# Norm, gate and choice of experts as one pipelined block in chunks of five node blocks

**Trace summary.** How to read it: one execution, slowest core, us unless ns; L and a number is a source line. 1 busy time by engine, 2 the same in 40 slices (tenths; PEclk the granted TensorE clock), 3 DMA queues, 4 the chain that set the end, 5 groups by cost and what they waited for, 6 DMA issues and landing times. The chain is left out here.

```text
span 3672.8 us, 36239 instructions
## 1 busy us (share of the span) xinstructions
PE 1901.4 (52%) x10027; PEld 1450.0 (39%) x10027; DVE 1666.4 (45%) x3631; ACT 800.7 (22%) x2302; POOL 2052.4 (56%) x2054
## 2 busy tenths in 40 slices
PE   3460004900003630000359999478888787259995
PEld 3230003400002310000259999445555453249995
DVE  4334444343335543333840000468888886442123
ACT  2113431100000200000213333224444443111110
POOL 2777775777776777776402222057777774313331
PEclk9555556555556655555659999779999998569997
DMA  4666665576664476666131223357667664224434
GB/s 116 200 211 204 203 202 173 182 230 208 203 203 161 145 249 205 210 203 202 38 133 48 70 94 105 87 174 217 204 206 210 208 193 151 79 101 156 129 98 131
DMA packets 260177, 600.51 MB, mean 164 GB/s; under 512 B 54528, under 2 KB 147037, under 8 KB 259663
## 3 DMA queue, kind: packets, MB, share of 16 engines
q0 software_dynamic: 94688, 260.18, 24.7%
q1 hardware_dynamic: 140348, 313.51, 23.7%
q10 hardware_dynamic: 25011, 25.36, 2.9%
HBM read 341.66 MB, written 258.21 MB: 163 GB/s over the span
## 5 line engine op out<-in xcount | busy, mean ns | idle before, releaser
L1297 POOL DMA_INDIRECT sb_layer_state<-dram_table,sb_src_at x1176 | 1149.6, 978 | 438.7 <-issue 438.1
L1335 DVE SCALAR_TENSOR_TENSOR sb_layer_state<-sb_layer_state,sb_keep_neg 128x256 f32<-128x256 f32 x1173 | 570.3, 486 | 918.4 <-DMA sb_layer_state<-dram_table,sb_src_at 841.7
L1688 POOL DMA_INDIRECT sb_att_at_src<-dram_head_table,sb_tile_src x416 | 488.7, 1175 | 256.4 <-issue 200.0
L2369 PEld LDWEIGHTS ps_L_ffn_h<-sb_new,sb_L_ffn_w_in 128*128 128x128 f32 x3840 | 451.8, 194 | 9.7 <-issue 1.9
L2369 PE MATMUL ps_L_ffn_h<-sb_new,sb_L_ffn_w_in 128*128 128x128 f32 x3840 | 453.0, 277 | 2.4 <-ACT sb_new L2413 2.4
L1434 PE MATMUL ps_layer_y<-sb_ident,sb_layer_state 128*128 128x128 f32 x6 | 2.1, 446 | 837.6 <-DVE sb_layer_state L1335 837.6
L2519 POOL DMA_INDIRECT dram_L_ffn_rows_out<-sb_new,sb_L_ffn_place x120 | 118.1, 984 | 493.5 <-DVE sb_new L2466 282.3
L1434 PEld LDWEIGHTS ps_layer_y<-sb_ident,sb_layer_state 128*128 128x128 f32 x6 | 0.9, 205 | 838.6 <-DVE sb_layer_state L1335 838.6
L2381 PE MATMUL ps_L_ffn_o<-sb_L_ffn_w_out,sb_new 128*128 128x256 f32 x1408 | 323.4, 379 | 0.0
L2381 PEld LDWEIGHTS ps_L_ffn_o<-sb_L_ffn_w_out,sb_new 128*128 128x128 f32 x1408 | 258.3, 190 | 30.3
L1736 PE MATMUL ps_att_h<-sb_att_rows,sb_att_spread 128*128 x832 | 262.3, 441 | 0.2 <-DVE sb_att_prod L1895 0.2
(11 more groups left out here) (393 smaller groups left out, 3006.2 us busy)
## 6 DMA issues: line engine op xcount, KB each, us to landing
dram_states<-sb_layer_state SPq DMA_DIRECT2D x165, 896.0 KB, 4.4
dram_head_states<-sb_cur SPq DMA_DIRECT2D x52, 1088.0 KB, 5.5
sb_L_ffn_w_in<-in_L_ffn_w_dram SPq DMA_DIRECT2D x38, 512.0 KB
sb_layer_state<-dram_table,sb_src_at POOLq DMA_INDIRECT x1176, 3.1
sb_att_nodes<-dram_tile_nodes SPq DMA_DIRECT2D x52, 256.0 KB, 6.7
sb_L_ffn_w_in<-in_L_ffn_W_dram SPq DMA_DIRECT2D x11, 1024.0 KB
sb_L_ffn_w_out<-in_L_ffn_W_dram SPq DMA_DIRECT2D x11, 1024.0 KB
sb_L_ffn_w_out<-in_L_ffn_w_dram SPq DMA_DIRECT2D x19, 512.0 KB
```

The source lines that it names most:

```text
L1297: pool.indirect_dma_start(out=state[:, c % U, :], out_offset=None, in_=table, in_offset=bass.IndirectOffsetOnAxis(ap=g.src_at[:, c:c + 1], ...
L1335: dve.scalar_tensor_tensor(out=state[:, c % U, :], in0=state[:, (c - 1) % U, :], scalar=g.keep_neg[:, c:c + 1], in1=state[:, c % U, :], op ...
L1688: pool.indirect_dma_start(out=at_src[:, t % SLOTS, :], out_offset=None, in_=table, in_offset=bass.IndirectOffsetOnAxis(ap=g.tile_src[:, t: ...
L2369: last = pe.matmul(ps_h[:, s, (j * HC + c) * P:(j * HC + c + 1) * P], w_in[:, k, j, half, c * P:(c + 1) * P], row_t[:, s, half * P:(half + ...
```

**Timings so far.**

| what | value |
|---|---|
| time, median of 3 runs | 3681.65 us (3675.99 to 3690.79) |
| time of the profiled execution | 3674.62 us |
| its span | 3672.8 us |
| first mixture: first statistics to first use of the best experts (L2131) | 1819.70 to 1872.69 us |
| second mixture: the same | 3174.86 to 3228.50 us |
| busy over the span: PE, DVE, ACT, POOL | 52%, 45%, 22%, 56% |

**Task.**

```
x = x + _L0_ffn_ref(_layernorm(x)[None], Wg, bg, W1, b1, W2, b2)[0]

gate_logits = xf @ Wg + bg                       # xf: the normed x, 3125 x 256
top_w, top_i = jax.lax.top_k(gate_logits, 2)
top_w = jax.nn.softmax(top_w, axis=-1)
...
for e in range(E):
    h = gelu(xf @ W1[e] + b1[e])
    out = out + w_dense[:, e:e + 1] * (h @ W2[e] + b2[e])
```

**Modification.**

`gate` takes the place of `normalise`, `dense` and the first part of `route` in both mixtures. VectorE works in chunks of five blocks, in the order: statistics of chunk 0; then for each i the statistics of chunk i + 1, the norm of chunk i, and the bias, the best values and their indices of chunk i - 1. All 25 blocks are normed by VectorE; ScalarE takes the square roots and the copies out of PSUM. The bias is added while VectorE takes the logits from PSUM. The normed table is stored in five DMAs, one a chunk. `route` begins with the difference of the two best logits.

```diff
@@ -1488,7 +1488,7 @@
 
 
 @staged
-def dense(g, name, x, weights, width, out, table=None, relu_bias=None, x_table=None):
+def dense(g, name, x, weights, width, out, table=None, relu_bias=None):
 
 
     nc = g.nc
@@ -1557,12 +1557,6 @@
                         sp.wait_ge(finished if relu_bias is not None else taken, b + R)
                         sp.dma_start(table_v[:, b:b + R, :], out[:, b:b + R, :]).then_inc(stored, 16)
                     sp.wait_ge(stored, 16 * (NB // R))
-
-            if x_table is not None:
-                @block.sync
-                def _(sp):
-                    sp.dma_start(x_table.rearrange("(p b) f -> p b f", p=P), x[:]).then_inc(stored, 16)
-                    sp.wait_ge(stored, 16)
 
 
 @staged
@@ -2076,7 +2070,130 @@
 
 
 @staged
-def route(g, m, logits, biases):
+def gate(g, m, x):
+
+    nc, n, X = g.nc, m.name, m.experts
+    R, BANKS = 5, 3
+    CHUNKS = NB // R
+    weights, biases = g.w[n], g.wide[n]
+    sem = lambda k: g.sem(n + "_gate_" + k)
+    m.best, m.which = g.sb(n + "_best", [P, NB, 8], ctx=m.ctx), g.sb(n + "_which", [P, NB, 8], U32, m.ctx)
+    stats_done, own, var_ready, std_ready, rstd_ready, normed = (sem("stats"), sem("chain"), sem("var"), sem("std"),
+                                                                 sem("rstd"), sem("normed"))
+    turned, copied, multiplied, taken, maxed, stored = (sem("turned"), sem("copied"), sem("multiplied"), sem("taken"),
+                                                        sem("maxed"), sem("stored"))
+    with ExitStack() as ctx:
+        sb = lambda k, s, d=F32: g.sb(n + "_gate_" + k, s, d, ctx)
+        var, std, rstd = sb("var", [P, NB]), sb("std", [P, NB]), sb("rstd", [P, NB])
+        logits, x_t = sb("logits", [P, NB, X]), sb("x_t", [P, BANKS, D])
+        ps_t = g.ps(n + "_gate_t", [P, BANKS, 512], ctx=ctx)
+        ps_y = g.ps(n + "_gate_y", [P, BANKS, 512], ctx=ctx)
+        with nc.Block() as block:
+            @block.vector
+            def _(dve):
+                def statistics(i):
+                    for b in range(R * i, R * (i + 1)):
+                        dve.bn_stats(g.stats[:, b, :], x[:, b, :]).then_inc(stats_done, 1)
+                    for b in range(R * i, R * (i + 1)):
+                        dve.wait_ge(stats_done, b + 1)
+                        dve.bn_aggr(g.moments[:, b, :], g.stats[:, b, :]).then_inc(own, 1)
+                    cols = slice(R * i, R * (i + 1))
+                    dve.wait_ge(own, R * (i + 1))
+                    dve.tensor_scalar(var[:, cols], g.moments[:, cols, 1], EPS, None, ALU.add).then_inc(var_ready, 1)
+
+                def centre(i):
+                    cols = slice(R * i, R * (i + 1))
+                    dve.wait_ge(std_ready, i + 1)
+                    dve.reciprocal(rstd[:, cols], std[:, cols]).then_inc(rstd_ready, 1)
+                    dve.wait_ge(rstd_ready, i + 1)
+                    for b in range(R * i, R * (i + 1)):
+                        dve.tensor_scalar(g.cur[:, b, :], x[:, b, :], g.moments[:, b, 0:1], rstd[:, b:b + 1],
+                                          ALU.subtract, ALU.mult).then_inc(normed, 1)
+
+                def choose(i):
+                    for b in range(R * i, R * (i + 1)):
+                        dve.wait_ge(multiplied, b + 1)
+                        dve.tensor_tensor(logits[:, b, :], ps_y[:, b % BANKS, 0:X], biases[:], ALU.add).then_inc(taken, 1)
+                        if b >= 1:
+                            best_of(b - 1)
+                        if b >= 2:
+                            place_of(b - 2)
+
+                def best_of(b):
+                    dve.wait_ge(taken, b + 1)
+                    dve.max(m.best[:, b, :], logits[:, b, :]).then_inc(maxed, 1)
+
+                def place_of(b):
+                    dve.wait_ge(maxed, b + 1)
+                    dve.max_index(m.which[:, b, :], m.best[:, b, :], logits[:, b, :])
+
+                statistics(0)
+                for i in range(CHUNKS + 1):
+                    if i + 1 < CHUNKS:
+                        statistics(i + 1)
+                    if i < CHUNKS:
+                        centre(i)
+                    if i >= 1:
+                        choose(i - 1)
+                best_of(NB - 1)
+                place_of(NB - 2)
+                place_of(NB - 1)
+
+            @block.scalar
+            def _(act):
+                def root(i):
+                    cols = slice(R * i, R * (i + 1))
+                    act.wait_ge(var_ready, i + 1)
+                    act.activation(std[:, cols], var[:, cols], ACT.Sqrt).then_inc(std_ready, 1)
+
+                root(0)
+                for i in range(CHUNKS):
+                    for b in range(R * i, R * (i + 1)):
+                        if b % R == 1 and i + 1 < CHUNKS:
+                            root(i + 1)
+                        act.wait_ge(turned, b + 1)
+
+                        if b >= BANKS:
+                            act.wait_ge(multiplied, b - BANKS + 1)
+                        act.copy(x_t[:, b % BANKS, :], ps_t[:, b % BANKS, 0:D]).then_inc(copied, 1)
+
+            @block.tensor
+            def _(pe):
+                def turn(b):
+                    pe.wait_ge(normed, b + 1)
+
+                    if b >= BANKS:
+                        pe.wait_ge(copied, b - BANKS + 1)
+                    for j in range(2):
+                        end = pe.transpose(ps_t[:, b % BANKS, j * P:(j + 1) * P], g.cur[:, b, j * P:(j + 1) * P], g.ident[:])
+                    end.then_inc(turned, 1)
+
+                turn(0)
+                turn(1)
+                for b in range(NB):
+                    if b + 2 < NB:
+                        turn(b + 2)
+                    pe.wait_ge(copied, b + 1)
+
+                    if b >= BANKS:
+                        pe.wait_ge(taken, b - BANKS + 1)
+                    for j in range(2):
+                        end = pe.matmul(ps_y[:, b % BANKS, 0:X], x_t[:, b % BANKS, j * P:(j + 1) * P], weights[:, j, :],
+                                        start=(j == 0), stop=(j == 1))
+                    end.then_inc(multiplied, 1)
+
+            @block.sync
+            def _(sp):
+                table_v = m.x_table.rearrange("(p b) f -> p b f", p=P)
+                for b in range(0, NB, R):
+                    sp.wait_ge(normed, b + R)
+                    sp.dma_start(table_v[:, b:b + R, :], g.cur[:, b:b + R, :]).then_inc(stored, 16)
+                sp.wait_ge(stored, 16 * (NB // R))
+
+@staged
+def route(g, m, biases):
 
 
 
@@ -2099,7 +2216,7 @@
                                                  g.sem(n + "_summed"), g.sem(n + "_totals"))
     with ExitStack() as ctx:
         sb = lambda k, s, d=F32: g.sb(n + "_" + k, s, d, ctx)
-        best, which = sb("best", [P, NB, 8]), sb("which", [P, NB, 8], U32)
+        best, which = m.best, m.which
         chosen, hot, upto = sb("chosen", [P, NB, 2]), sb("hot", [P, C, X]), sb("upto", [P, C, X])
         gap, total = sb("gap", [P, NB]), sb("total", [P, NB])
         across, expert_sum = sb("across", [P, X]), sb("expert_sum", [P, X])
@@ -2122,12 +2239,6 @@
             def _(dve):
                 ch = Chain(dve, own)
                 ch.mark(dve.tensor_scalar(no_node[:], g.part_index[:], N // NB - 0.5, -1000.0, ALU.is_gt, ALU.mult))
-                ch.link(dve.tensor_tensor(logits[:], logits[:], g.wide[n][:].unsqueeze(1).broadcast_to([P, NB, X]), ALU.add))
-                for b in range(NB):
-                    ch.mark(dve.max(best[:, b, :], logits[:, b, 0:X]))
-                dve.wait_ge(own, ch.n)
-                for b in range(NB):
-                    ch.mark(dve.max_index(which[:, b, :], best[:, b, :], logits[:, b, 0:X]))
                 dve.tensor_tensor(gap[:], best[:, :, 1], best[:, :, 0], ALU.subtract).then_inc(gap_ready, 1)
                 dve.wait_ge(own, ch.n)
                 ch.link(dve.tensor_copy(chosen[:], which[:, :, 0:2]))
@@ -2528,13 +2639,11 @@
 
 def mixture(g, m, x, biases, weights_in, weights_out, out=None):
 
-    normalise(g, m.name + "_norm", x, g.cur)
     with ExitStack() as ctx:
         m.ctx = ctx
         m.nothing = weights_out[0, 0:1, 0:1]
-        logits = g.sb(m.name + "_logits", [P, NB, m.experts], ctx=ctx)
-        dense(g, m.name + "_gate", g.cur, g.w[m.name], m.experts, logits, x_table=m.x_table)
-        route(g, m, logits, biases)
+        gate(g, m, x)
+        route(g, m, biases)
         experts(g, m, weights_in, weights_out, x, out)
```

**Forecast.** VectorE's norm, TensorE's gate and VectorE's choice stand in line, all 53.0 us of each mixture on the path that sets the end. Savings of 10.5 + 13.5 = 24 us give 3657 us, range 3645 to 3669.

**Effect.** Faster: a run takes 0.65% less time than it did.

The changed kernel took 3661.86 us (median of 10 runs, 3644.97 to 3663.92) beside 3682.46 us (10 runs, 3666.10 to 3690.79) for the kernel before: a ratio of 0.9935, 95% interval 0.992 to 0.995, so 18 to 29 us less; the two medians lie 20.6 us apart, inside that interval. The profiled execution took 3663.92 us, its span is 3661.9 us.

The account below looks back on a forecast made before the run.

Parts of the forecast that it names:

- TensorE's start: In each mixture's gate: TensorE starts about 5.5 us in, not 17, after two chunks of statistics and the first normed block.
- A longer cycle because three banks hold three blocks: In the gate: five-block cycle some 6.7 us instead of 5.9, in three of the five, about 2.5 us more.
- The last block's handling and one barrier: At the gate's end: taking, best and index of the last block and one barrier add 1.5 us.
- About 13.5 us off each mixture: Each mixture's norm, gate and choice: about 39.5 us instead of 53.0, 13.5 fewer.
- Three us given back to the load of the experts' biases in the first mixture: First mixture's route: sums come 5.7 us earlier, so about 3 us of waiting for the bias DMA come to light.
- The five stores end under TensorE's work: In the gate: the five stores of the normed table end while TensorE still works; no size given.
- The sum of 24 us: Whole kernel: 10.5 us from the first mixture plus 13.5 from the second, 24 us less, giving 3657 us.
- The other side, engines in strict turn at 59 us a mixture: In the gate: chunks and banks force strict turns, 6 us more each mixture, 3694 us; slower by over 0.5%: 0.03.

**Why the prediction was right.**

The main cause, stated outright: before, VectorE's norm (17.0 us), TensorE's gate (30.3 us) and VectorE's choice (5.7 us) stood in line in each mixture; now TensorE starts 5.1 us after the first statistics instead of 17.0, and the choice runs in VectorE's gaps. From the first statistics to the difference of the two best logits, the time fell from 53.0 to 38.5 us in the first mixture and from 53.6 to 38.7 in the second. With the chunked norm alone it was 43.2 and 44.0 us, with the choice moved alone 47.9 in both: about two thirds of the gain is the early start and one third the choice.

- **TensorE's start, forecast 5.5 us in.** It came at 5.1: two chunks of statistics took 2.2 us each, not 2.4. In the 2.4, 0.4 us a chunk for handovers was an estimate; about half of it came.
- **A longer cycle because three banks hold three blocks, forecast 2.5 us a mixture.** The forecast had VectorE away from the logits for 4.4 us of each five-block cycle, statistics and norm of later chunks, and the cycle at 6.7 us, in three of the five. VectorE was away for 4.0 us and the cycle was 6.8; that the total came so close is in part luck, since the rest of the cycle was 0.5 us longer than forecast. TensorE had to wait in three chunks. With five banks and nothing else changed the cycle fell to 5.9 us and the two mixtures by 2.6 and 2.7 us. The Trainium skill, in Perfetto Trace Analysis, Optimization Strategy, says of "consistent bubbles" that the same gap repeating on the engine that should be saturated can mean too little SBUF or PSUM for the next tile. The trace agrees: TensorE waited 0.60 and 0.61 us in successive chunks, and not at all with five banks.
- **The last block's handling and one barrier, forecast 1.5 us.** From the end of TensorE's last product to the difference of the two best it took 1.1 us (1856.04 to 1857.17).
- **About 13.5 us off each mixture.** Measured 14.5 and 14.9. In the first, TensorE's start and the last block's handling were each 0.4 us shorter than forecast, and TensorE's own work was 29.7 us and not 30. The second mixture took 53.6 us before and not 53.0, which the forecast left out.
- **Three us given back to the load of the experts' biases in the first mixture.** The stretch up to the totals grew from 3.9 to 6.9 us; with that load issued in the gate instead it was 3.9 again.
- **The five stores end under TensorE's work.** They did: the last had landed and SyncE waited another 6.7 us for TensorE to end, in both mixtures.
- **The sum of 24 us, 3657 us.** The mixtures gave 14.5 + 14.9 - 3.0 = 26.4 us in the traces, and the ratio of 0.9935 makes 24 us (18 to 29); a repeat of both kernels gave 0.9943, 21 us (14 to 28). The median of the first runs, 3661.86 us, lies 5 us above the forecast, inside the range.
- **The other side, engines in strict turn at 59 us a mixture.** It did not come about: VectorE worked 23.1 us of the 32.9 us in which TensorE ran the gate.

What a pair of single profiles would have hidden: their spans differ by 10.9 us only. The attention between the two mixtures, the same instructions in both kernels, took 809 us in one and 826 us in the other. A second profile of the kernel before had 830 us there and one of the changed kernel 820, so a difference of that size comes without the change. Why that stretch varies is left open.

**What to carry to other kernels.**

When two engines each fill a stage and stand idle in the other's, split the data into chunks and run the second engine on chunk i while the first prepares chunk i + 1: the gain is bounded by the shorter stage less the start-up ahead of the first block (17.0 - 5.1 = 11.9 us here; the chunked norm alone gave 9.8, the rest went to TensorE's waits for a bank). Then look at two things that such a change uncovers: how many buffers lie between the engines, which must cover the time that the first engine is away (4.0 us here, against 1.17 us a block, so more than three; five were enough, four were not tried), and loads that were hidden behind the work that went away (3.0 us here). The Trainium skill, PSUM — Partial Sum Buffer, Specifications (TRN2), gives eight banks per partition; three for the turned blocks and five for the products use all eight, and no run here shows the limit itself.

**What the runs showed of the hardware that was not expected.**

TensorE's granted clock stayed at 0.50, the 1.2 GHz level, all through the gate, though TensorE was busy for 29.7 of 30.3 us before and 30.7 of 32.9 us after; over the first mixture's experts (1906 to 2360 us of the kernel before) it was 0.95. Later in the first route, the 50 small matmuls that place the rows took 5.5 us in the first profile of the kernel before and 6.6 us in that of the changed kernel, with the granted clock at 0.67 and 0.56 in that stretch, which began at 0.50 after 19 us without work for TensorE and rose to the higher level (2.4 GHz) before it ended. That is not the change's doing: in the second profiles the same matmuls took 6.0 us in the kernel before and 5.8 us in the changed one, at 0.62 and 0.64. The rise falls into this stretch at another point from one execution to the next, which is worth about 1 us; no run tried what moves it.
